# Down sums in another order, block sums of down weights spread over units, and each group's first gate unit moved between up and down units

## What was changed

It does five things. In a down unit VectorE adds first, and GpSimd adds its copy to each block after VectorE's add; VectorE waits only for GpSimd's add to the same block one group earlier. ScalarE's copies of down units get buffers of their own place (`sD`) and wait for GpSimd's adds of two units before. The four sums of a down weight block are made in units j = 1, 2, 2 and 3 in place of j = 2, 3, 3 and the next 0. The first gate unit of each group but group 0 is put between the up and the down units of the group before. At the end the row statistics of a unit are taken one unit later, every row tile has its own scalars, and the last row tile is scaled by VectorE in place of ScalarE.

```diff
+_add("G", NG, (0, 0))
 for _q in range(8):
     for _k in range(4):
-        _add("G", NG, (_q, _k))
+        if _k > 0:
+            _add("G", NG, (_q, _k))
         _add("U", NU, (_q, _k))
+    if _q < 7:
+        _add("G", NG, (_q + 1, 0))
...
+        sD = [[at(f"sd{i}{b}", M + 2048 * (2 * i + b), 256, F32) for b in range(2)] for i in range(3)]
...
 # GpSimd, a down unit
                     e.wait_ge(m_s1, n + 1)
-                    e.tensor_tensor(acc[j][:, lo], sS[0][n % 2][:, :], acc[j][:, lo],
+                    e.wait_ge(m_c11, n + 1)
+                    e.tensor_tensor(acc[j][:, lo], sD[0][n % 2][:, :], acc[j][:, lo],
+                                    op=ALU.add).then_inc(m_us, 1)
+                    e.wait_ge(m_s2, n + 1)
+                    e.wait_ge(m_c21, n + 1)
+                    e.tensor_tensor(acc[j][:, hi], sD[2][n % 2][:, :], acc[j][:, hi],
                                     op=ALU.add).then_inc(m_us, 1)
                     e.wait_ge(m_s7, n + 1)
-                    e.tensor_tensor(acc[j + 4][:, hi], sS[1][n % 2][:, :], acc[j + 4][:, hi],
-                                    op=ALU.add).then_inc(m_us, 1)
-                    e.wait_ge(m_s2, n + 1)
-                    e.tensor_tensor(acc[j][:, hi], sS[2][n % 2][:, :], acc[j][:, hi],
+                    e.wait_ge(m_c22, n + 1)
+                    e.tensor_tensor(acc[j + 4][:, hi], sD[1][n % 2][:, :], acc[j + 4][:, hi],
                                     op=ALU.add).then_inc(m_us, 1)
...
 # ScalarE
+            def copy_free(n, done, i):
+                if n >= 2:
+                    e.wait_ge(done, n - 1)
+                if n >= 2 and UNITS[n - 2][0] == "D":
+                    e.wait_ge(m_us, 3 * ROW_OF[n - 2] + i)
...
 # VectorE, down_block
-                if i:
-                    e.wait_ge(m_us, 3 * ROW_OF[n] + i)
+                if q > 0 and i:
+                    e.wait_ge(m_us, 3 * ROW_OF[ND[q - 1, o, j]] + i)
...
 # VectorE, a down unit (v: the next use of the ring)
                     e.wait_ge(m_z, n + 1)
-                    down_block(n, 2, 0, 256, 3, m_c21)
-                    final_stats(n, 0)
+                    down_block(n, 2, 0, 256, 2, m_c21)
                     e.wait_ge(m_u4, n + 1)
-                    down_block(n, 0, 1, 256, 2, m_c22)
+                    down_block(n, 0, 1, 256, 3, m_c22)
                     if q < 7 or o < 2:
+                        if j == 1:
+                            ring_sum(v, 0)
                         if j == 2:
-                            ring_sum(v, 0)
-                        if j == 3:
                             ring_sum(v, 1)
                             ring_sum(v, 2)
-                            if q == 7 and o == 1:
-                                for i in range(3):
-                                    ring_sum(95, i)
+                        if j == 3:
+                            ring_sum(v, 3)
+                    # ring_sum(95, ...) likewise over j = 1, 2, 2, 3 of q == 7, o == 1
+                    i = n - ND[7, 0, 0]
+                    if i > 0:
+                        final_stats(n - 1, 0)
+                        final_stats(n - 1, 1)
```

More of the change, by code:

```diff
@@ L99 @@
 ROW_OF = {n: i for i, n in enumerate(ROWS)}
+USES = []
+for _n, (_kind, _key) in enumerate(UNITS):
+    if _kind in "GUD" and (_kind,) + _key[:2] not in USES:
+        USES.append((_kind,) + _key[:2])
+USE_OF = {u: v for v, u in enumerate(USES)}
 def build_nc():
@@ L216, in build_nc @@
         lnc = at("lnc", M + 18816, 32, F32)[:, :].rearrange("p (a k) -> p a k", a=2)
+        lnf = at("lnf", M + 18432, 128, F32)[:, :].rearrange("p (a k) -> p a k", a=8)
         col = at("col", M + 19968, 32, F32)
@@ L292, in build_nc @@
         m_fo = sem("m_fo")
+        m_fv = sem("m_fv")
         m_out = sems("m_out", 2)
@@ L309, in use_of @@
             kind, key = UNITS[n]
[L310 to L314, removed]
+            return USE_OF[(kind,) + key[:2]]
         def use_end(v):
[L318 to L321, removed]
+            kind, q, k = USES[v]
+            return ND[q, k, 3] if kind == "D" else (NU if kind == "U" else NG)[q, k]
         def use_rows(v):
[L324 to L327, removed]
+            kind, q, k = USES[v]
+            return {"G": wg, "U": wu, "D": wd}[kind][q * 4 + k]
         def slot(v):
@@ L491, in _ @@
                     q, o, j = key
-                    i = 3 * ROW_OF[n]
                     lo, hi = slice(o * 512, o * 512 + 256), slice(o * 512 + 256, o * 512 + 512)
-                    if (q, o, j) == (0, 0, 0):
-                        e.wait_ge(m_yb, 16 * 8)
                     e.wait_ge(m_s1, n + 1)
-                    e.tensor_tensor(acc[j][:, lo], sS[0][n % 2][:, :], acc[j][:, lo],
+                    e.wait_ge(m_c11, n + 1)
[4 more added lines that the diff above has]
+                    e.tensor_tensor(acc[j][:, hi], sD[2][n % 2][:, :], acc[j][:, hi],
                                     op=ALU.add).then_inc(m_us, 1)
                     e.wait_ge(m_s7, n + 1)
-                    e.tensor_tensor(acc[j + 4][:, hi], sS[1][n % 2][:, :], acc[j + 4][:, hi],
-                                    op=ALU.add).then_inc(m_us, 1)
-                    e.wait_ge(m_s2, n + 1)
-                    e.tensor_tensor(acc[j][:, hi], sS[2][n % 2][:, :], acc[j][:, hi],
+                    e.wait_ge(m_c22, n + 1)
+                    e.tensor_tensor(acc[j + 4][:, hi], sD[1][n % 2][:, :], acc[j + 4][:, hi],
                                     op=ALU.add).then_inc(m_us, 1)
@@ L571, in _ @@
             for L in range(8):
-                e.wait_ge(m_fo, L + 1)
+                e.wait_ge(*((m_fo, L + 1) if L < 7 else (m_fv, 1)))
                 e.dma_start(out=out[L * 128:(L + 1) * 128, :],
@@ L1053, in early_last @@
                 p5(n)
[L1055 to L1079, removed]
+            for n in range(NG[0, 0], NUNIT):
+                kind, key = UNITS[n]
+                if n == NG[0, 0]:
+                    p1(n)
+                    p7(n)
+                    p6(n)
+                    p2(n)
+                    p4(n)
+                    p5(n)
+                elif kind in "GU":
+                    early_last(n)
+                elif n == ND[7, 0, 0]:
+                    e.wait_ge(m_c11, n)
+                    p1(n)
+                    p3(n - 1)
+                    p2(n)
+                    e.wait_ge(m_pt, 16 * 8)
+                    p7(n)
+                    p6(n)
+                    p4(n)
+                    p5(n)
+                else:
+                    if key[1:] == (0, 0):
+                        e.wait_ge(m_pt, 16 * (key[0] + 1))
+                    plain(n)
             p3(NUNIT - 1)
@@ L1087, in buf @@
                     return sL[i][n % 2][:, :]
+                if UNITS[n][0] == "D":
+                    return sD[i][n % 2][:, :]
                 return sS[i][n % 2][:, :]
@@ L1094, in scale_of @@
                 return {"U": 1.0 / DOWN, "D": DOWN}.get(UNITS[n][0], 1.0)
+            def copy_free(n, done, i):
[3 more added lines that the diff above has]
+                    e.wait_ge(m_us, 3 * ROW_OF[n - 2] + i)
             def copy_s1(n):
                 e.wait_ge(m_p1, n + 1)
-                if n >= 2:
-                    e.wait_ge(m_c11, n - 1)
+                copy_free(n, m_c11, 1)
                 e.activation(buf(n, 0), PS[3 * (n % 2)][:, 0:width(n)], AF.Identity,
@@ L1104, in copy_s7 @@
                 e.wait_ge(m_p7, n + 1)
-                if n >= 2:
-                    e.wait_ge(m_c22, n - 1)
+                copy_free(n, m_c22, 3)
                 e.activation(buf(n, 1), PS[3 * (n % 2) + 2][:, 0:width(n)], AF.Identity,
@@ L1111, in copy_s2 @@
                 e.wait_ge(m_u2, n + 1)
-                if n >= 2:
-                    e.wait_ge(m_c21, n - 1)
+                copy_free(n, m_c21, 2)
                 e.activation(buf(n, 2), PS[3 * (n % 2)][:, 0:width(n)], AF.Identity,
@@ L1373, in final_root @@
             def final_root(L):
-                c = lnc[:, L % 2, :]
+                c = lnf[:, L, :]
                 e.wait_ge(m_na, L + 1)
-                if L >= 2:
-                    e.wait_ge(m_fr, 2 * (L - 1))
                 e.activation(c[:, 3:4], c[:, 1:2], AF.Sqrt, bias=eps5).then_inc(m_fs, 1)
             def final_rows(L):
-                c = lnc[:, L % 2, :]
+                c = lnf[:, L, :]
                 e.wait_ge(m_fr, 2 * L + 2)
@@ L1436, in _ @@
                 e.wait_ge(m_yst[b], 16 * (7 if b == 0 else 1))
[L1437 to L1443, removed]
+            for n in range(NG[0, 0], NUNIT):
+                kind, key = UNITS[n]
+                v = use_of(n) + 1
+                copy_s1(n)
+                if UNITS[n - 1][0] == "G":
+                    block12(n - 1)
+                if kind == "G":
                     signs(v, 0)
-                    if k == 0 and q > 0:
-                        e.wait_ge(m_c21, n)
                     copy_s7(n)
@@ L1454, in _ @@
                     silu(n, 3)
```

(78 more changed lines are left out.)

## The computation

```python
x = layernorm(x + attention(x))            # chunked linear attention, 16 heads of 128
def ffn(x):                                # D = 2048, H = 8192
    xq = activation_quant(rms_norm(x))
    g = silu(xq @ sign(W_g).T)
    u = xq @ sign(W_u).T
    return (g * u) @ sign(W_d).T
out = layernorm(x + ffn(x))
```

## The kernel as it stood

| | |
|---|---|
| median of 3 runs | 2762.72 us |
| the profiled execution, its time | 2755.11 us |
| its span (slowest core, core 3) | 2753.6 us |
| spans of the 8 cores | 2721.3 to 2753.6 us |
| PE busy | 2411.1 us (88%) |
| VectorE busy | 1490.0 us (54%) |
| ScalarE busy | 1170.4 us (43%) |
| GpSimd busy | 549.2 us (20%) |
| chain that ended last | PE 70%, DVE 11%, issue 8%, POOL 5%, ACT 3%, DMA 3% |

### Profiler output for the unedited kernel

How to read it: one execution, slowest core, us unless ns; L and a number is a source line. 1 busy time by engine, 2 the same in 40 slices (tenths; PEclk the granted TensorE clock), 3 DMA queues, 4 the chain that set the end, 5 groups by cost and what they waited for, 6 DMA issues and landing times.

```text
span 2753.6 us, 54444 instructions; the slowest of 8 cores (2721.3 to 2753.6 us)
## 1 busy us (share of the span) xinstructions
PE 2411.1 (88%) x17904; PEld 1712.9 (62%) x17904; DVE 1490.0 (54%) x2663; ACT 1170.4 (43%) x2251; POOL 549.2 (20%) x776
## 2 busy tenths in 40 slices
PE   3999999998999999758498998989989798897985
PEld 2888788877887888646345546455454544546443
DVE  3554545455545554456645555555555555555565
ACT  0223223332333333435564555545555454554544
POOL 2220112101210210012102205032140412305022
PEclk8999789999999999989699999999999999999997
DMA  9875754646514221422553453444434344353432
GB/s 167 170 148 122 134 101 101 123 144 126 146 63 154 70 74 60 152 91 109 167 135 67 77 92 62 79 75 78 77 71 84 66 88 73 67 92 62 83 71 123
DMA packets 42332, 278.49 MB, mean 101 GB/s; under 512 B 16688, under 2 KB 16688, under 8 KB 16720
## 3 DMA queue, kind: packets, MB, share of 16 engines
q0 software_dynamic: 19312, 159.66, 33.1%
q1 hardware_dynamic: 22176, 106.96, 11.5%
q10 hardware_dynamic: 576, 8.39, 0.8%
HBM read 389.42 MB, written 53.48 MB: 161 GB/s over the span
## 4 chain that ended last, share of the span: by engine, by line
PE 70%; DVE 11%; issue 8%; POOL 5%; ACT 3%; DMA 3%; DVEq 1%; ACTq 0%; POOLq 0%; SPq 0%
PE ps L624 65%; POOL acc L503 2%; DMA wv_s<-wv 2%; DVE acc L2008 2%; POOL acc L500 1%; DMA x_s<-x 1%; POOL acc L497 1%; ACT ss L1114 1%; DVE sl L1981 1%; DVE praw L1988 1%; PE ps L758 1%; PE ps L743 1%; PE ps L738 1%; DVE x_s L1521 1%; DVE lnc L1824 1%
## 5 line engine op out<-in xcount | busy, mean ns | idle before, releaser
L624 PE MATMUL ps<-ofm,ring 128*128 128x512 f16 x2048 | 471.9, 380 | 23.1 <-DVE praw L1988 15.2
L624 PE MATMUL ps<-x_s,wk_s 128*128 128x256 f16 x3584 | 440.0, 279 | 58.7 <-DMA x_s<-xs 24.4
L624 PE MATMUL ps<-wv_s,x_s 128*128 128x256 f16 x3584 | 443.9, 278 | 13.9 <-DVE wv_s L1498 8.5
L624 PEld LDWEIGHTS ps<-x_s,wk_s 128*128 128x128 f16 x3584 | 354.1, 100 | 116.3 <-issue 65.6
L1371 ACT ACTIVATE ring<-ring 128x1024 bf16<-128x1024 bf16 x384 | 398.5, 1048 | 0.0
L624 PE MATMUL ps<-ring,praw 128*128 128x256 bf16 x2048 | 293.5, 277 | 118.3 <-DVE acc L2008 60.6
L624 PEld LDWEIGHTS ps<-wv_s,x_s 128*128 128x128 f16 x3584 | 354.1, 100 | 66.6 <-issue 16.5
L624 PEld LDWEIGHTS ps<-ofm,ring 128*128 128x128 bf16 x2048 | 198.2, 98 | 271.3 <-issue 42.4
L624 PE MATMUL ps<-xqT,ring 128*128 128x512 f16 x1536 | 352.4, 379 | 0.0
L2008 DVE SCALAR_TENSOR_TENSOR acc<-ps,acc 128x256 f32<-128x256 f32 x512 | 206.8, 421 | 235.7 <-PE ps L624 119.0
L1100 ACT ACTIVATE ss<-ps 128x256 f32<-128x256 f32 x288 | 110.0, 382 | 510.4 <-PE ps L624 510.3
(11 more groups left out here) (167 smaller groups left out, 2834.0 us busy)
## 6 DMA issues: line engine op xcount, KB each, us to landing
x_s<-x SPq DMA_DIRECT2D x24, 2048.0 KB, 13.2
ring<-wg POOLq DMA_DIRECT2D x32, 1024.0 KB, 8.4
ring<-wu POOLq DMA_DIRECT2D x32, 1024.0 KB, 8.4
ring<-wd POOLq DMA_DIRECT2D x32, 1024.0 KB, 8.4
x_s<-xs POOLq DMA_DIRECT2D x8, 2048.0 KB, 21.0
x<-x_s SPq DMA_DIRECT2D x8, 2048.0 KB, 10.4
wk_s<-wk POOLq DMA_DIRECT2D x8, 1024.0 KB, 7.5
wv_s<-wv POOLq DMA_DIRECT2D x4, 2048.0 KB, 12.4
```

The lines of the kernel that those rows point to most:

```text
L624: mm = e.matmul(PS[bank][:, 0:width], lt, rt, start=(first and dt == 0), stop=(last and dt == depth - 1), skip_group_check=True)
```

## On the chip

The edit saved 4.5% of the run time.

The changed kernel takes 2645.53 us (median of 3 runs, 2620.35 to 2774.32). The ratio to before is 0.9554, 95% interval 0.9433 to 0.9674; ratios here leave executions out in which one die ran at a lower clock than the other.

What follows compares the result with a forecast made beforehand. TensorE was taken to set the pace, held up by the hand-over of sums; 115 us (seven groups at 16.5) + 18 (last group) - 5 (new waits) = 128, so 2762.7 becomes 2635 us, 8 times in 10 within 2618 to 2662.

Steps and rivals of the forecast that it cites:

- the cost of new waits: ScalarE's copies waiting for GpSimd's adds of two units before, and ring loads with a shorter period: 5 us in all.
- The main cause: In down units p3 waits for VectorE's last add, which stands behind GpSimd's adds to the same blocks.
- Four down units: Took 16.3 us against 12.2 without waits; 0.4 of the 4.1 lost stays; a group gives 13 us.
- The gate unit between up and down hides 3.5 us in groups 0 to 6: At the start of each group's down units, the moved gate unit hides TensorE's 3.5 us wait for pT.
- The last group: From 2652 on, some 85 us become 67 with VectorE setting the pace, 18 saved; the output-store tail gains nothing.
- The slower side: GpSimd falls behind, ScalarE's copies wait, 112 down units take 4.2 us each: 28 us more, 2791; slower given 0.02.

## Looking back

### Why the prediction was right, and the step that was mis-sized

The forecast was 2635 us within 2618 to 2662, from 2762.7; measured were 2645.5. Direction and main mechanism held; one term, the cost of new waits, was far too small, and others missed in ways that partly cancel. In the seven groups the kernel gained 96.8 us where 115 less 5 were forecast, in the last group 23.5 where 18 were. That the time came within 11 us of the forecast is in part luck also because of the start of the feed-forward part, which differs by up to 46 us over the cores of the profiled kernels, more than the width of the stated range, and is not the change's doing. Its lines, point by point:

**The main cause** was said to be that p3 of a down unit waits for VectorE's last add, which stands behind GpSimd's adds to the same blocks. It is. The change took 96.8 us off the stretch that holds seven of the eight groups (1274.7 to 1177.9 us), and with the old order of the adds alone put back into the changed kernel that stretch grew by 73.1 us, to 1250.9, and the kernel took 2695 us. PE's waits for VectorE's add in that stretch went from 47.7 us to 0.2, and were 57.2 with the old order put back. With the ring sums put back alone the stretch grew by 24.1 us, with the gate unit put back alone by 17.8. The three add up to 115, more than 96.8; a likely reading, not tested, is that in the kernel before the waits partly stood in each other's shadow.

**Four down units** were said to lose 3.6 us, of which a group would give 13. The figures behind it, 16.3 against 12.2 less a wait of 0.4 for a sign, make 3.7. Four units now take 13.05 us in place of 16.29, 3.24 less. The sign's wait of 0.45 us stays, as forecast. The forecast put the loss down to "VectorE's late add and the ring sums made too late" and did not see that the longest wait, 1.6 us once in four units, had a cause of its own: GpSimd issued a weight load ahead of its adds, and the load stood waiting for PE. With the old order of the adds put back but the load behind them, that wait was 0.26 us, four units took 14.36 us in place of 15.69, and the stretch was 30 us shorter. With VectorE adding first, the same load only makes GpSimd late, and PE waits for GpSimd no more.

**The failed step** is the term of 5 us in all for new waits, beside "The gate unit between up and down hides 3.5 us in groups 0 to 6". The gate unit hides them, but its move opens a new one at the seam where the down units follow it: PE's p7 of the first down unit wants two ring sums that VectorE makes only after the gate unit's last block, and p1 ahead of it lasts 0.44 us. That is 2.08 us a group, 14.5 in all, with 2.1 more for a copy, and matmuls at the lower clock behind two of the seven. So a group gave 96.8/7 = 13.8 us and not 16.5. In a run with p3 of the gate unit moved ahead of that p7 the stretch fell by another 16.7 us, to 1161.1, which sizes the missed term: 16.7 us where 5 were allowed. (1274.7 - 1161.1)/7 = 16.2 us a group is near the forecast of 16.5, but not by its two terms. With the gate unit put back alone the stretch was 1195.6 us, so everything else gave (1274.7 - 1195.6)/7 = 11.3 us a group where 13 were forecast, and the moved gate unit with p3 ahead 34.5/7 = 4.9 where 3.5 were. The kernel before waited 24.4 us for `pT` in those groups. Behind each such wait the granted clock fell too (0.57 to 0.76 in the lowest 4 us of each group), and the forecast put nothing down for that; what it cost was not measured apart. The kernel with p3 ahead took 2606 us. The seam's wait could have been read from the change: it put the down unit's short order (p1, p7) where a gate or up unit has p1 and then p3 of 1.73 us ahead of p7.

**The last group** was to save 18 us, with VectorE setting the pace and its tail of stores unchanged. It saved 23.5 (105.6 to 82.1 us), with VectorE busy for 61.7 us of it; from PE's last matmuls that read `pT` to the end it is 19.4 us before and 18.8 after. The forecast set VectorE's 63 us against 85, but they belong to the 104 us from 2650 on; in the 85 from 2652 VectorE was busy for 58.5. That VectorE alone sets the pace is not shown: in the 63 us from 2562 on after the change it is busy for 54.9 and PE for 54.1. Putting back the adds or the sums alone cost only 3.1 us each there, and the gate unit at most 1.0 (with it put back six of the eight cores were quicker there than with the change), so most of that gain hangs on what all these runs kept, or on the parts together. Before, VectorE took one row statistic of 0.69 us between two of a unit's adds; now both come after them. That this is the cause was not tried.

**The slower side**, GpSimd falling behind so that down units take 4.2 us, did not come (the 3.95 us that it started from stands in no row; 16.29/4 is 4.07): ScalarE's copies do wait for GpSimd (35.1 us for one of its adds, 74 times, in the seven groups), but PE's waits for such copies are 2.1 and 1.5 us in all. The forecast of new waits had named these copies and the ring loads, and not the sums at the seam, where the new wait came.

### What to carry to other kernels

Where two engines add into the same block, let the one that frees the accumulator for PE go first, and the one that works from a copy second. Look at what stands in an engine's queue ahead of such work: a DMA issue that waits for PE delays every add behind it, and so the engines that wait for those. When units of different length are put next to each other, check each seam: a short product no longer covers the preparation that a long one did.

### What the runs showed of the hardware

GpSimd's adds take longer while VectorE makes a ring sum (two bf16 inputs from SBUF), but not while VectorE adds from PSUM. The timeline of both engines in the changed kernel:

```profile
1685.11 0.73 POOL L503 TENSOR_TENSOR acc<-sd,acc 128x256 f32<-128x256 f32 x1 [1.01 <-DVE acc L2016]
1685.44 0.42 DVE L2016 SCALAR_TENSOR_TENSOR acc<-ps,acc 128x256 f32<-128x256 f32 x1
1685.78 0.68 DVE L1952 TENSOR_TENSOR ring<-ring 128x1024 bf16<-128x1024 bf16 x1
1685.80 1.25 POOL L507 TENSOR_TENSOR acc<-sd,acc 128x256 f32<-128x256 f32 x1
```

Over the whole run the median of that add (L507) is 1174 ns, where the one before it (L503) has 726; with the ring sums in their old place, where they meet less often, it is 728. VectorE's sum can lengthen too: one that began at 1689.49 us, beside the end of such an add, took 1.21 us in place of 0.68. The Trainium skill's page "GPSIMD Engine Reference", section "Key points", says that GpSimd shares its SBUF interfaces with VectorE, with contention from VectorE instructions that have two SBUF inputs or run in a two-port mode; the trace agrees. PE's waits in the seven groups show no cost of the longer adds.

TensorE's clock fell behind two of the seven gaps at the seam, the third and the sixth, and not behind the others; a second profile of the same kernel has the same two. After the third gap of 2.08 us at a seam, eight matmuls of 512 columns took 3.19 us, after the second 1.89:

```profile
1802.01 0.60 PE L632 MATMUL ps<-ring,praw 128*128 128x256 bf16 x4
1804.68 1.01 PE L632 MATMUL ps<-ring,praw 128*128 128x256 bf16 x4 [2.08 <-DVE ring L1956]
1805.49 3.19 PE L632 MATMUL ps<-ofm,ring 128*128 128x512 f16 x8
...
1809.84 1.03 PE L632 MATMUL ps<-ring,pT 128*128 128x256 bf16 x8 [0.29 <-ACT sd L1123]
```

The granted clock was 0.56 from 1804.6 to 1808.5 us, most of it at the lower level of 1.2 GHz, and 1.00 from 1653 to 1657 us behind a like gap. From p1 to p6 this seam took 7.83 us (1802.01 to 1809.84), where five others took 6.16 or 6.17. The section "Part 1: The HAM clock gate" of the Trainium skill's page "TensorE: Matmul & The Clock Gate" says that the clock follows how busy PE has been of late; the trace agrees in that each low stretch in the seven groups came right after a gap, though gaps of the same 2.08 us were followed by either level. So a gap can cost more than its own length: behind the wait of 3.43 us in the kernel before, the clock was 0.57 from 1648 to 1652 us.
